# Selective scan beside attention and experts: the second token half runs reversed, totals added by VectorE

## The edit

The second half's tokens are put on the partitions in reversed order (by products with a matrix `flip`), its triangles are turned (`upfrom`, `below`), and results are turned back in a product with `flip`. The running sum of the first half ends on partition 127; there VectorE multiplies the finished sum by a column that is 1 on partition 127 alone, for 32 partitions x 512 columns, and adds it to the second half's inputs. The product with `ones` is gone. Chunks now alternate between the halves (c = k % 2), so the chunk before an odd one holds its total. In VectorE's phase inputs and weights stand ahead of `run_outs`. GpSimd's addition of u*D becomes a product into the same bank.

```diff
@@ constants and buffers
+    EDGE = slice(P - 32, P)
...
-        ysum = sb("ysum", [P, 4 * D])
+        ysum = sb("ysum", [P, T, 4 * D])
...
-        uD_b = sb("uD_b", [P, 2, T, P])
+        uD_b = sb("uD_b", [P, 3, T, P])
@@ quarter(k)
-            return k // 4, slice((k % 4) * 512, (k % 4 + 1) * 512), range((k % 4) * 4, (k % 4) * 4 + 4)
+            q = k // T
+            return k % T, slice(q * 512, (q + 1) * 512), range(q * 4, q * 4 + 4)
@@ gpsimd
-            def scan_skip(b):
-                pool.wait_ge(*scan_pool.at("y1", b))
-                y = y_b[:, b % 2]
-                pool.tensor_tensor(y, y, uD_b[:, b % 2], ALU.add).then_inc(*scan_pool.done("yD"))
...
-                    if half in (8, 10, 12) and cm is not None and not late(cm):
+                    if half in (10, 12, 14) and cm is not None and not late(cm):
                         scan_sum(cm, half // 2 - 3)
@@ vector: scan_delta
-                dve.tensor_tensor(du_b[:, b % 2], delta[:], u_s[:], ALU.mult).then_inc(*scan_dve.done("du"))
+                dve.tensor_tensor(du_b[:, b % 2, 0], delta[:, 0], u_s[:, 0], ALU.mult)
+                dve.wait_ge(*scan_pe.at("dpre", b))
+                dve.tensor_tensor(du_b[:, b % 2, 1], delta[:, 1], ma[:, 3 * P:4 * P], ALU.mult).then_inc(*scan_dve.done("du"))
@@ vector: scan_inputs
-                last.then_inc(*scan_dve.done(f"P{k}"))
+                if c == 0:
+                    last.then_inc(*scan_dve.done(f"P{k}"))
+                    return
+                last.then_inc(*scan_dve.done(f"own{k}"))
+                dve.wait_ge(*scan_pe.at(f"S{k - 1}", b))
+                dve.wait_ge(*scan_dve.at(f"own{k}", b))
+                dve.scalar_tensor_tensor(out=Pw[EDGE, c, s], in0=sc[2 + (k - 1) % 2][EDGE], scalar=ident[EDGE, P - 1:P], in1=Pw[EDGE, c, s],
+                                         op0=ALU.mult, op1=ALU.add).then_inc(*scan_dve.done(f"P{k}"))
@@ vector: phase
-                    run_outs(n, half)
                     if half % 2 == 1 and cm is not None:
                         scan_inputs(cm, half // 2)
                     if half % 2 == 0 and half >= 4 and cm is not None:
                         scan_weigh(cm, half // 2 - 2)
                     if half in (0, 2) and ct is not None:
                         scan_weigh(ct, 6 + half // 2)
+                    run_outs(n, half)
@@ tensor: scan_uT, scan_dpre, scan_R
-                transposes(ma, u_s, scan_pe, "uT")
+                pe.transpose(ma[:, 0:P], u_s[:, 0, :], ident[:])
+                pe.matmul(ma[:, P:2 * P], u_s[:, 1, :], flip[:], start=True, stop=True).then_inc(*scan_pe.done("uT"))
...
+                pe.matmul(ma[:, 3 * P:4 * P], flip[:], u_s[:, 1, :], start=True, stop=True)
                 token_products(ma, dlrT, wdt_s, scan_pe, "dpre")
...
-                pe.matmul(ma[:, P:2 * P], after[:], delta[:, 1, :], start=True, stop=True).then_inc(*scan_pe.done("R"))
+                pe.matmul(ma[:, P:2 * P], below[:], delta[:, 1, :], start=True, stop=True).then_inc(*scan_pe.done("R"))
@@ tensor: scan_sums
-                products = [(upto, Pw[:, c, s])]
-                if c == 1:
-                    products += [(ones, Pw[:, 0, s])]
-                for m, (w, v) in enumerate(products):
-                    last = pe.matmul(sc[2 + k % 2][:], w[:], v, start=(m == 0), stop=(m == len(products) - 1))
-                last.then_inc(*scan_pe.done(f"S{k}"))
+                pe.matmul(sc[2 + k % 2][:], (upto, upfrom)[c][:], Pw[:, c, s], start=True, stop=True).then_inc(*scan_pe.done(f"S{k}"))
@@ tensor: scan_yT (late_sum likewise)
-                pe.wait_ge(*scan_pool.at("yD", b))
-                transposes(ma, y_b[:, b % 2], scan_pe, "yT")
+                pe.wait_ge(*scan_pool.at("uD", b))
+                pe.wait_ge(*scan_pool.at("y1", b))
+                for c in range(T):
+                    y = ma[:, c * P:(c + 1) * P]
+                    pe.matmul(y, uD_b[:, b % 3, c], ident[:], start=True, stop=False)
+                    last = pe.matmul(y, y_b[:, b % 2, c], (ident, flip)[c][:], start=False, stop=True)
+                last.then_inc(*scan_pe.done("yT"))
```

More of the change, by code:

```diff
@@ L141, in moe_hybrid_kernel @@
     LATE = 7
-    CONSTS = 6 + 2 * E + NB + 1 + 2 * len(SEGS) + 3
+    CONSTS = 9 + 2 * E + NB + 1 + 2 * len(SEGS) + 6
     HG = 4
@@ L160, in sem @@
             return ctx.enter_context(nc.semaphore(name))
-        ident = sb("ident", [P, P])
+        ident_pad = sb("ident_pad", [P, T * P])
+        ident = ident_pad[:, 0:P]
         upto = sb("upto", [P, P])
@@ L169, in moe_hybrid_kernel @@
         ones = sb("ones", [P, P])
+        upfrom = sb("upfrom", [P, P])
+        below = sb("below", [P, P])
+        flip = sb("flip", [P, P])
         iota8 = sb("iota8", [P, E])
@@ L346, in moe_hybrid_kernel @@
         scan_dve = Parts(Progress(sem("scan_dve"), ["st0", "stats0", "stats1", "u0", "u", "dpre", "dneg", "delta", "du"]),
-                         Progress(sem("scan_in_dve"), [f"P{k}" for k in chunks]),
+                         Progress(sem("scan_in_dve"), [e for k in chunks for e in ([f"P{k}"] if k % T == 0 else [f"own{k}", f"P{k}"])]),
                          Progress(sem("scan_out_dve"), [f"X{k}" for k in chunks]),
@@ L361, in moe_hybrid_kernel @@
                           Progress(sem("scan_arg_pool"), [f"arg{k}" for k in chunks]),
-                          Progress(sem("scan_add_pool"), ["add1", "add2", "add3", "half0", "y0", "add5", "add6", "add7", "half1", "y1", "yD"]))
+                          Progress(sem("scan_add_pool"), ["add2", "add3", "add4", "add5", "add6", "half0", "y0", "add7", "half1", "y1"]))
         ROUTE = ["diff", "hot", "sum", "rec", "w", "inc", "gt", "nb", "iend", "ist", "a1", "a2", "a3", "a4", "posf", "pos", "le", "cnt", "eb"]
@@ L606, in _ @@
                 pool.dma_start(dst[:], src.partition_broadcast(P)).then_inc(w_scan, 16)
-            pool.memset(ident[:], 0.0).then_inc(c_pool, 1)
+            pool.memset(ident_pad[:], 0.0).then_inc(c_pool, 1)
             pool.memset(upto[:], 1.0).then_inc(c_pool, 1)
@@ L610, in _ @@
             pool.memset(ones[:], 1.0).then_inc(c_pool, 1)
+            pool.memset(flip[:], 0.0).then_inc(c_pool, 1)
+            pool.memset(upfrom[:], 1.0).then_inc(c_pool, 1)
+            pool.memset(below[:], 1.0).then_inc(c_pool, 1)
             for e in range(E):
@@ L621, in _ @@
             pool.memset(scan_eps[:], SCAN_EPS).then_inc(c_pool, 1)
-            pool.wait_ge(c_pool, CONSTS - 3)
+            pool.wait_ge(c_pool, CONSTS - 6)
             pool.affine_select(out=ident[:], in_=ident[:], compare_op=ALU.not_equal, fill=1.0, base=0,
@@ L630, in _ @@
                                pattern=[[-1, P]], channel_multiplier=1).then_inc(c_pool, 1)
+            pool.affine_select(out=flip[:], in_=flip[:], compare_op=ALU.not_equal, fill=1.0, base=1 - P,
+                               pattern=[[1, P]], channel_multiplier=1).then_inc(c_pool, 1)
+            pool.affine_select(out=upfrom[:], in_=upfrom[:], compare_op=ALU.is_ge, fill=0.0, base=0,
+                               pattern=[[-1, P]], channel_multiplier=1).then_inc(c_pool, 1)
+            pool.affine_select(out=below[:], in_=below[:], compare_op=ALU.is_gt, fill=0.0, base=0,
+                               pattern=[[1, P]], channel_multiplier=-1).then_inc(c_pool, 1)
             pool.wait_ge(w_attn, W_ATTN)
@@ L654, in scan_sum @@
             def scan_sum(b, k):
-                c = k // 4
+                c = k % T
+                total = ysum[:, c]
                 pool.wait_ge(*scan_dve.at(f"X{k}", b))
[L658 to L663, removed]
+                if k // T == 1:
+                    wait_latest(pool, (scan_pool, f"y{c}", b - 1))
+                    pool.tensor_tensor(total, rec_slot(k - T), rec_slot(k), ALU.add).then_inc(*scan_pool.done(f"add{k}"))
                     return
-                pool.wait_ge(*scan_pool.at(f"add{k - 1}", b))
-                pool.tensor_tensor(ysum[:], ysum[:], rec_slot(k), ALU.add).then_inc(*scan_pool.done(f"add{k}"))
-                if k % 4 == 3:
+                pool.wait_ge(*scan_pool.at(f"add{k - T}", b))
+                pool.tensor_tensor(total, total, rec_slot(k), ALU.add).then_inc(*scan_pool.done(f"add{k}"))
+                if k + T >= CHUNKS:
                     pool.wait_ge(*scan_pool.at(f"add{k}", b))
-                    pool.tensor_tensor(ysum[:, 0:2 * D], ysum[:, 0:2 * D], ysum[:, 2 * D:4 * D],
+                    pool.tensor_tensor(total[:, 0:2 * D], total[:, 0:2 * D], total[:, 2 * D:4 * D],
                                        ALU.add).then_inc(*scan_pool.done(f"half{c}"))
@@ L672, in scan_sum @@
                     wait_latest(pool, (scan_pe, "yT", b - 2))
-                    pool.tensor_tensor(y_b[:, b % 2, c], ysum[:, 0:D], ysum[:, D:2 * D], ALU.add).then_inc(*scan_pool.done(f"y{c}"))
+                    pool.tensor_tensor(y_b[:, b % 2, c], total[:, 0:D], total[:, D:2 * D], ALU.add).then_inc(*scan_pool.done(f"y{c}"))
```

(32 more changed lines are left out.)

## The computation

```python
def selective_scan(u, delta, A, B, C, D):          # A = -exp(A_log), 16 states
    dA = jnp.einsum('bld,dn->bldn', delta, A)
    dB_u = jnp.einsum('bld,bld,bln->bldn', delta, u, B)
    dA_shift = jnp.concatenate([dA[:, 1:], jnp.zeros_like(dA[:, :1])], axis=1)
    dA_cumsum = jnp.exp(jnp.flip(jnp.cumsum(jnp.flip(dA_shift, axis=1), axis=1), axis=1))
    xs = jnp.cumsum(dB_u * dA_cumsum, axis=1) / (dA_cumsum + 1e-12)
    y = jnp.einsum('bldn,bln->bld', xs, C)
    return y + u * D
```

## The kernel as it stood

| what | value |
|---|---|
| measured time, median of 3 | 1328.04 us |
| the profiled execution's own time / its span | 1315.08 us / 1313.3 us |
| TensorE busy | 1020.6 us (78%) |
| VectorE busy | 863.6 us (66%) |
| ScalarE busy | 719.3 us (55%) |
| GpSimd busy | 591.4 us (45%) |
| mean granted TensorE clock | 0.83 |
| chain that ended last: TensorE / VectorE / ScalarE | 50% / 21% / 11% of the span |
| of it the scan's sums on TensorE (L1417) | 11% of the span |

### One profiled run, no edit

One profiled execution on the slowest core, in us unless ns is written; L12 is line 12 of the kernel. 1 busy time (PEld: TensorE's weight loads), 2 busy tenths in 40 slices (PEclk: granted clock), 3 DMA queues, 4 the chain that ended last, 5 costly groups with the idle time before them and its releaser, 6 DMA issues.

```text
span 1313.3 us, 19304 instructions
## 1 busy us (share of the span) xinstructions
PE 1020.6 (78%) x5509; PEld 762.4 (58%) x5509; DVE 863.6 (66%) x2958; ACT 719.3 (55%) x2042; POOL 591.4 (45%) x660
## 2 busy tenths in 40 slices
PE   2677669764998987889896669888888897887783
PEld 1444458643766643466664247667676776666673
DVE  3667666683788878688878975576566687455221
ACT  3888567764777765677765335445345444332120
POOL 3200400034254455835347778545474648654322
PEclk9555579965898966589887579999899999788986
DMA  9400047303243200044320045545465563566773
GB/s 253 130 0 1 29 143 220 105 25 110 81 141 103 61 14 12 29 149 140 115 69 14 21 136 175 163 122 184 148 187 165 161 205 110 168 188 197 213 223 95
DMA packets 109721, 157.86 MB, mean 120 GB/s; under 512 B 10064, under 2 KB 79696, under 8 KB 109488
## 3 DMA queue, kind: packets, MB, share of 16 engines
q1 hardware_dynamic: 96736, 136.34, 33.9%
q0 software_dynamic: 8528, 18.19, 4.5%
q10 hardware_dynamic: 4352, 2.10, 0.6%
HBM read 129.52 MB, written 31.26 MB: 122 GB/s over the span
## 4 chain that ended last, share of the span: by engine, by line
PE 50%; DVE 21%; ACT 11%; issue 7%; POOL 6%; DMA 3%; another core or an unknown queue 2%; SPq 0%; POOLq 0%; DVEq 0%; ACTq 0%
PE h_bank L1503 11%; PE h_bank L1512 11%; PE sc_bank L1417 11%; ACT sc_bank L803 5%; DVE Pw L1059 5%; PE mix_bank L1335 4%; PE sc_bank L1357 3%; ACT qk L794 3%; DVE nmx_b L1004 2%; DVE rings L1070 2%; POOL xg L708 2%; DVE qk L991 2%; PE sc_bank L1434 2%; PE h_bank L1494 1%
## 5 line engine op out<-in xcount | busy, mean ns | idle before, releaser
L651 POOL TENSOR_TENSOR rings<-Rs_b,Abc 128x512 f32<-128x512 f32 x128 | 163.1, 1275 | 283.8 <-DVE Pw L1059 270.3
L803 ACT ACTIVATE sc_bank<-sc_bank,nmx_b 128x256 f32<-128x256 f32 x512 | 228.8, 451 | 52.0 <-DVE nmx_b L1004 48.9
L875 ACT ACTIVATE hid<-h_bank 128x512 f32<-128x512 f32 x191 | 112.8, 597 | 257.7 <-PE h_bank L1503 214.3
L1417 PE MATMUL sc_bank<-Pw,upto 128*128 128x512 f32 x256 | 162.8, 722 | 86.7 <-DVE Pw L1059 84.0
L1503 PE MATMUL h_bank<-xT,wring 128*128 128x128 f32 x1528 | 213.3, 296 | 19.4 <-DVE xT L1187 14.8
L1503 PEld LDWEIGHTS h_bank<-xT,wring 128*128 128x128 f32 x1528 | 196.2, 207 | 34.7 <-DVE xT L1187 23.1
L1512 PE MATMUL h_bank<-wring,hid 128*128 128x128 f32 x1528 | 199.4, 284 | 17.1 <-ACT hid L875 13.7
L1004 DVE TENSOR_REDUCE nmx_b<-sc_bank 128x2 f32<-128x512 f32 x256 | 171.2, 683 | 59.9 <-PE sc_bank L1357 50.8
L1512 PEld LDWEIGHTS h_bank<-wring,hid 128*128 128x128 f32 x1528 | 186.8, 198 | 21.3 <-ACT hid L875 15.8
L1196 DVE COPY eos<-h_bank 128x128 f32<-128x128 f32 x191 | 53.6, 289 | 217.2 <-PE h_bank L1512 175.7
L721 POOL DMA_INDIRECT gbuf<-yg,pos x128 | 124.6, 973 | 106.8 <-DVE X L1180 40.4
(11 more groups left out here) (174 smaller groups left out, 1510.9 us busy)
## 6 DMA issues: line engine op xcount, KB each, us to landing
wring<-wcat SPq DMA_DIRECT2D x191, 512.0 KB
stage<-xg SPq DMA_DIRECT2D x41, 256.0 KB, 5.8
yg<-eos SPq DMA_DIRECT2D x41, 256.0 KB
wcat<-in_w SPq DMA_DIRECT2D x16, 256.0 KB, 5.6
xg<-stage SPq DMA_DIRECT2D x2, 1536.0 KB, 11.7
X<-in_x SPq DMA_DIRECT2D x16, 128.0 KB, 5.7
xg<-xnb,pos POOLq DMA_INDIRECT x128
gbuf<-yg,pos POOLq DMA_INDIRECT x128
```

What stands on the lines that cost most here:

```text
L651: pool.tensor_tensor(exp_slot(k).rearrange("p (n d) -> p n d", d=D), Rs[:, c].unsqueeze(1).broadcast_to([P, 4, D]), Abc[:, s].rearrange("p ...
L803: last = act.activation(s[:, c * L:(c + 1) * L], s[:, c * L:(c + 1) * L], ACT.Exp, bias=nmx_b[:, b % 2, c, r:r + 1], accum_out=Z_b[:, b % ...
L1417: last = pe.matmul(sc[2 + k % 2][:], w[:], v, start=(m == 0), stop=(m == len(products) - 1))
```

## A guess before measuring

No engine was taken to bound the kernel alone; TensorE and VectorE hand each other the scan. Gains of 46 and 3 us less costs of 14 and 5 us made 30 us less, 1298 us, range 1268 to 1324 us.

## Measured

The kernel now needs 1.6% more time.

The changed kernel took 1348.62 us, median of 10 runs (1340.94 to 1354.08), beside 1328.05 us before (10 runs): a ratio of 1.016, 95% interval 1.0131 to 1.0189. It is slower by 1.6%, where 1298 us was forecast, and it lies outside the range of 1268 to 1324 us. The profiled execution took 1350.06 us, its span 1348.3 us.

A forecast was written before the change was run, and what follows sets the result against it.

The forecast's parts named there:

- additions on VectorE: In the scan on VectorE: 64 additions of 512 columns out of PSUM, about 44 us busy, some 14 us counted as lost.
- products with `ones` removed: In the scan's sums on TensorE: 76.7 us of products go, some 60% counted on the chain, 46 us gained.
- inputs and weights ahead of the evictions: In VectorE's program: should shorten TensorE's 84 us wait for `Pw`, while the evictions have slack; 3 us gained.
- turning the halves round: On TensorE ahead of the delta weights: 16 x 2 records with `flip`, 11 us, about half on the path; 5 us lost.
- The busy shares that were read: Scan with experts: TensorE leads, 88 us of 100 against 66; scan with attention: VectorE leads, 83 against 73.
- the addition's wait for the previous sum: On VectorE before each addition: should cost little, the sum being issued a half earlier, ahead of work already waited for.
- The way to the other side: VectorE bounds more of the scan, all 44 us count, transposes wait on evictions: 1345 us; slower by over 1%, chance 0.11.

## Review

### Why the prediction was wrong

The main cause of the slowdown is the 64 additions on VectorE. Left out of the changed kernel, the ratio to the kernel before goes from 1.016 to 0.9844: they cost 42 us (32 to 51), while the removal of the products with ones, tried alone in the kernel before, gains 29 us (22 to 37).

| term of the sum | forecast | measured |
|---|---|---|
| additions on VectorE | +14 us | +42 us |
| products with `ones` removed | -46 us | -29 us |
| inputs and weights ahead of the evictions | -3 us | -7 us |
| turning the halves round, and what was not counted | +5 us | +15 us, by difference |
| together | -30 us | +21 us |

- **The price of the additions is the step that failed, with 28 of the 51 us between the forecast and the measured time.** Their size was foreseen: 44 us from the score maxima, 48.6 us in the trace, 759 ns each. But only 14 us of it were counted, because VectorE held 21% of the span on the chain that ended last, a third of its own busy time. That is a mean over stages with different limits. Beside attention (from the scan of the first sequence to that of the eighth, 389.9 us in the kernel before) 19.75 us of additions made the changed kernel 30.3 us longer than it was without them. Beside experts (from the eighth to the last, 402.3 us) 24.3 us of them cost 10.8 us. These two are differences of single traces, which can be off by some us.
- **The busy shares that were read did not show it.** The prediction said that VectorE leads beside attention, 83 us of 100 against TensorE's 73, and then did not use it. That was one window. Over the whole stretch TensorE was the busier engine in the kernel before, 340.1 against 311.8 of 389.9 us, and the additions cost more than their own time all the same. There each of the two is busy for about four fifths of the time or more, and they hand each other the scan; beside experts VectorE was busy for 277.1 of 402.3 us.
- **The step more was left out.** The prediction said that the addition's wait for the previous sum should cost little, and so it did: VectorE stood idle 7.0 us before all 64 additions. But the next sum on TensorE now waits for one step more. With the additions at full size, written where nothing reads them and nothing waits for them, the ratio was 1.0039, 16 us under the change and 26 us over the kernel without additions, and TensorE's idle time before the second half's sums went from 71.8 to 52.5 us. So about 26 of the 42 us are the time that VectorE is held, and about 16 what is waited for. With additions of 8 columns, which keep every wait but are shorter, it was 0.9968, 25 us under the change.
- **The removed products were overpriced.** 60% of their 76.7 us was taken as gain, 46 us, since the sums held 144 us on the chain. Alone the removal gave 29 us, 38%. In that trace TensorE's busy time fell by only 41.3 us, as the instructions left took longer (beside attention the granted clock was 0.79 for 0.83), and its idle time over the span rose by 18 us, of it 13.5 before the sums, which wait for the inputs (86.7 to 100.2 us).
- **The order was right in sign.** 3 us gained were forecast, 7 us (3 to 11) measured when the order alone was put into the kernel before; with the evictions in front again the changed kernel took a ratio of 1.023. The reason given is not shown: with the order alone the sums waited 7.2 us less (86.7 to 79.5) and the transposes 10.7 us more (27.6 to 38.3).
- **The rest was too small.** 5 us were counted for turning the halves round, from 32 records with `flip` ahead of the delta weights. What is left of the sum is 21 + 29 + 7 - 42 = 15 us (3 to 28), under the assumption that the parts add up. Between the kernel before without the products with `ones` and the changed kernel without the additions, TensorE has 90 records more: those 32 (7.2 us), and 58 for turning the scan's inputs and results and for u*D, which the prediction put at nothing; its busy time goes from 979.3 to 991.7 us. The order of chunks and stages differs there too, and none of these parts was tried alone, so how the 15 us divide stays open.
- **The way to the other side** was named at 1345 us: all additions count, and inputs ahead of the evictions make the transposes wait. The first half is what happened; the second did not cost time on balance, and the removal that it did not doubt was overpriced. That 1345 lies near the measured 1348.62 us is in part luck.

How a busy VectorE costs more than its own time is seen in TensorE. Beside attention TensorE idled (the stretch less its busy time) 58.0 us of 385.8 without the additions, at a granted clock of 0.80, and 69.1 us of 416.1 with them, at 0.76; in the kernel before it was 49.8 us of 389.9, at 0.83. For almost the same number of instructions it was busy 19.2 us longer with the additions than without, so about two thirds of the 30.3 us appear as TensorE's busy time, more of it spent at 1.2 GHz in place of 2.4. The Trainium skill, page "TensorE: Matmul & The Clock Gate", section "What's actually happening", says that "the default state is throttled, and activity releases the throttle"; these three stretches agree, in that the clock is lower where TensorE idles longer. Between stages that does not hold: beside experts TensorE idled 70.8 us of 402.3 in the kernel before, at 0.93. No run here held the clock and changed the idle time alone, so the clock's own part is argued and not shown.

### What to carry to other kernels

Price new work by the stage that it falls into and by its place there, not by its engine's share of the chain over the whole span: here 19.75 us of it cost 30.3 us in a stage where two engines that hand each other work were both busy for about 80% of the time or more, and 24.3 us cost 10.8 us in a stage where the engine was busy for 69%. Take the shares over the whole stage and not from one window. Price removed work with what its own engine and the others then do with the time: 76.7 us of products gave 29 us. Before moving work from one engine to another, leave the old work out of the old kernel once, which needs none of the new form (29 us gained), and set it against the new work at its full busy time (44 us by the estimate from the score maxima; 42 us were paid).

### What the hardware showed

The addition covers 32 partitions and still takes 759 ns at 512 columns, more than the score maximum over 128 partitions and 512 columns (683 ns), which is another operation. At 8 columns it takes 235 ns, so 504 columns cost 524 ns, 1.04 ns each, and on a straight line through the two widths about 227 ns are there whatever the width. The same operation over all 128 partitions, one input also in PSUM, is in the changed kernel's trace, where the scan weights its sums in 128 columns:

```profile
L1085 DVE SCALAR_TENSOR_TENSOR rings<-sc_bank,bc_b,rings 128x128 f32<-128x128 f32 x512 | 143.0, 341 | 1.4
```

It takes 341 ns, and the line gives 360 ns for 32 partitions and 128 columns. The Trainium skill, page "VectorE: DVE Perf Modes", section "Why `tensor_reduce` can't reduce along partition axis", says that VectorE streams along the free dimension and that each of the 128 lanes is a pipeline of its own; these rows agree: the columns set the time, and touching a quarter of the partitions saves nothing.
